# A four-layer transformer on eight cores: the head rebuilt with permutation matmuls, and a new order of the work

## Chip, cores and metric

One Trainium2 chip, eight cores. Every core computes 128 of the 2 x 512 output tokens, with no exchange between cores. The metric is the device time of the slowest core, in microseconds (us).

## What is computed

Seven attention stages in four layers, on x of (2, 512, 128), with 16 heads of 8. A core keeps all 512 tokens of its batch in four units of 128 tokens, because the third self-attention needs keys from all of them. The stages are SELF0 (full self-attention), CROSS0 (77 context tokens), WINDOW (windows of 64), TOPK16 (context attention over the 16 best keys), SELF2 (self-attention with rotary positions and a mask), CROSS2 and CROSS3. From SELF2 on a core needs queries of its own 128 tokens only.

```python
# layer 0, self-attention then context attention then MLP (layers 1 to 3 alike)
h = layernorm(x) * (1 + scale) + shift          # scale, shift, gate from silu(cond) @ W_mod
q, k, v = split(h @ W_qkv + b_qkv)
a = softmax(q @ k.T / sqrt(8)) @ v              # per head
x = x + gate * (a @ W_proj + b_proj)
...
# layer 1, context attention
top_s, top_i = top_k(scores, 16)
o = softmax(top_s) @ take(v, top_i)
```

## The kernel before

**Order.** `program` (line 302) is a planner: it takes the steps of each unit as streams, with costs from `steps` (227), dependences from `needs_of`, and ranks from the table `RANK`, and writes one order per engine (`PE_ORDER`, `DVE_ORDER`, `ACT_ORDER`, `POOL_ORDER`, `SP_ORDER`) and the PSUM bank of each product. The engines run these orders strictly, one instruction after another, with semaphores. Everything in the list `FIRST` (216) stands ahead of the planned part, on each engine in the same order. Where the planner sees TensorE idle it puts filler matmuls (`keep_warm`, 1339), on a zeroed tile `idle`.

**Head.** SP loads X, the columns, the modulation weights of layer 0, the identity and the first weights. DVE and POOL normalise the four units one by one: BN_STATS, BN_AGGR and an added epsilon on DVE (`spread`, 1058), a power on POOL (L825), xhat on DVE (L1105). DVE widens the conditioning (`acts_wide`, L1112), on which TensorE's modulation product (L1361) waits. TensorE turns xhat (L1321), ACT makes hT (L964), and TensorE computes k, q (L1379) and v for all 512 tokens at once.

**Query and key stacks.** Scores are computed in bf16, with each fp32 number split in three bf16 parts (ACT's first part L970, `split` 1069). Six products of parts are summed by stacking the parts over 96 partitions: QS holds 16 heads, KS 8 pairs of heads. Every part must move to other partitions, which DMAs do: `move_keys` (709, L714) and `move_queries` (717, L723), 12 for queries and 6 for keys, from SP and POOL. `stacks_placed` (1323) makes TensorE wait for all of them. The rows that hold zeros in QS are set once by memsets (L802, L1051).

**First stage.** For each unit, 64 products in all (16 heads, four units; "mx", L1411) give the scores only so that DVE can take their maximum (L1236). The maxima are split, turned ("mT", L1321), moved by ACT (L1004) and an SP DMA into three rows of QS (L776). Then the scores are computed again with the keys on the output partitions ("ex", L1539), ACT takes the exponential (L937), and "pv" (L1583) sums the values. The context's keys and values (L1513, L1517) and the second modulation are in `FIRST`, the gates (L1523, L1311) among the maxima.

**Top 16.** For a block of four rows of heads, DVE finds eight maxima (L1255), replaces them (L1261), finds eight more (L1267) and replaces these (L1083); POOL masks the exponentials (L838, L839).

**SELF2.** Each unit's rotated keys are split on DVE and moved by DMAs as above; unit 0 also moves queries ("qmove", POOL). The scores (L1421, L1422) wait for the stacks of all four units.

Of the kernel before, what the change touches and what calls it, by code (L numbers as in the profile page):

```python
# [33 lines left out]


# [18 lines left out]
Q_PART = [0, 0, 1, 1, 0, 2]  # L54
K_PART = [0, 1, 0, 1, 2, 0]

OF_FIRST = [i for i, part in enumerate(K_PART) if part == 0]
OF_LATER = [i for part in (1, 2) for i in range(len(K_PART)) if K_PART[i] == part]
H2 = H // 2
QK_ROWS = 2 * len(Q_PART) * D  # L60
# [21 lines left out]
FIRST_MODS = 2  # L82
# [28 lines left out]
ADA_FIRST = ADA_AT[1][0]  # L111
# [16 lines left out]
def prep(s, b):  # L128
# [5 lines left out]
    if s == SELF2:  # L134
        return norm + [(n, u) for n in (("k", "ks", "v") if b else ("k", "ks", "q", "qs", "v"))] + [("stack", u)] \
            + ([] if b else [("qmove", u)])
# [40 lines left out]
def probabilities_of(s, b):  # L177
# [20 lines left out]
def post(s, b):  # L198
# [7 lines left out]
    if s == NSTAGE - 1:  # L206
# [20 lines left out]
def steps(x):  # L227


    name, s = x[0], x[1][0] if x[0] not in ("gate", "kb") else None  # L230
# [9 lines left out]
    if name in ("q", "k") and s == WINDOW:  # L240
# [4 lines left out]
            "v": [("T", (0.4 if s == WINDOW else 0.22) * n), ("V", 0.3 * more)], "stack": [("V", 0.9 * more), ("P", 1.0), ("D", 3.5)],  # L245
            "qmove": [("P", 6.0), ("D", 2.0)],
# [15 lines left out]
def needs_of(stream):  # L262
# [4 lines left out]
    for x in stream:  # L267
        name, u = x[0], x[1]
        s, b = u if isinstance(u, tuple) else (None, None)
        before[x] = [last[n] for n in NEEDS.get(name, ()) if n in last]  # L270
        within[x] = []
        if name == "tk":
# [1453 lines left out]
```

## Time and profile before

| | |
|---|---|
| Time, median of 3 runs | 365.01 us (364.31 to 368.63) |
| Span of the profiled execution, slowest core | 363.1 us (the page gives no time of its own around it; cores 357.4 to 363.1) |
| Busy, PE / DVE / ACT / POOL | 296.4 / 220.0 / 190.9 / 99.0 us |
| Filler matmuls on PE (L1343) | 59.3 us in 225 instructions |
| Mean granted TensorE clock, slowest core | 0.925 |

The rows below name a start in us from the span's start, a duration, the engine, the line, the operation, output and inputs, shapes, and a count where rows were merged; in brackets the idle time before and what ended it. In a row of stretches stand, after its length, the busy time and number of instructions of PE, PEld (weight loads), DVE, ACT and POOL, then the granted TensorE clock as a share of 2.4 GHz, the mean busy share of the DMA engines, and GB/s. Fp32 matmuls show as two instructions each in the trace, and as one in the order.

### The profile page before, as it was taken

Reading aid. Unit: us, or ns where it says so; the run is one execution under the profiler, and the core shown is the slowest. Engines: PE = TensorE matmul, PEld = TensorE weight load, DVE = VectorE, ACT = ScalarE, POOL = GpSimd, SP = SyncE. Lnnn points to the kernel's source line nnn. Section 1 sums busy time; section 2 is a strip of 40 time slices with the busy share of each in tenths; the row PEclk is TensorE's granted clock in tenths of the full one; section 3 lists DMA queues with packets and bytes.
Section 4 is the critical chain, followed back from the end, with each engine's and each line's share of the span. In section 5 each row is a group of like instructions: output and inputs, shape, how many; then the busy total and the mean of one; then the engine's idle time right before and its main releaser. Section 6 shows DMA issues by size and latency. Waiting matters only on the chain.

```text
span 363.1 us, 7954 instructions; the slowest of 8 cores (357.4 to 363.1 us)
## 1 busy us (share of the span) xinstructions
PE 296.4 (82%) x2856; PEld 187.0 (52%) x2856; DVE 220.0 (61%) x860; ACT 190.9 (53%) x535; POOL 99.0 (27%) x145
## 2 busy tenths in 40 slices
PE   0395197999999999999999987856998299888786
PEld 0274042435445676887877644443676055544443
DVE  7634189959652466543586789999566446523232
ACT  3130001675788799599785745765343046517343
POOL 4753137001010111420122446357384300000110
PEclk9995588999999999999895999998799769999999
DMA  7448980000000000000000000000010200000000
GB/s 201 176 60 109 195 340 21 2 3 3 1 2 2 4 3 2 0 3 2 2 5 1 3 2 1 2 2 2 22 25 0 66 0 2 2 0 4 0 0 9
DMA packets 7513, 11.58 MB, mean 32 GB/s; under 512 B 3797, under 2 KB 6050, under 8 KB 7090
## 3 DMA queue, kind: packets, MB, share of 16 engines
q1 hardware_dynamic: 6360, 7.85, 9.6%
q10 hardware_dynamic: 522, 2.46, 1.9%
q0 software_dynamic: 592, 0.76, 1.1%
q8 instruction: 23, 0.38, 0.4%
q14 instruction: 16, 0.13, 0.1%
HBM read 8.40 MB, written 0.07 MB: 23 GB/s over the span
## 4 chain that ended last, share of the span: by engine, by line
PE 51%; DVE 24%; ACT 9%; DMA 5%; issue 5%; SPq 3%; POOL 2%; ACTq 0%; DVEq 0%; POOLq 0%
PE bank L1321 11%; PE outputs L1583 5%; PE bank L1539 5%; PE bank L1450 5%; DMA QS<-parts 4%; PE bank L1411 3%; PE bank L1343 3%; DVE left L1083 3%; DVE left L1261 3%; ACT PQ L1014 2%; PE bank L1502 2%; PE bank L1436 2%; PE bank L1488 2%; DVE top L1255 2%; SPq L723 2%
## 5 line engine op out<-in xcount | busy, mean ns | idle before, releaser
L825 POOL TENSOR_TENSOR rstd<-veps,half_neg 128x1 f32<-128x1 f32 x31 | 17.5, 565 | 168.6 <-DVE veps L1067 166.7
L1343 PE MATMUL bank<-idle 128*128 128x512 bf16 (+12 forms) x225 | 59.3, 343 | 3.3 <-DVE mmax L1236 1.7
L1236 DVE TENSOR_REDUCE mmax<-bank 128x1 f32<-128x512 f32 x64 | 40.5, 684 | 18.6 <-PE bank L1411 18.2
L1243 DVE TENSOR_REDUCE shift<-bank 128x4 f32<-128x308 f32 (+2 forms) x56 | 28.6, 519 | 34.6 <-PE bank L1450 17.3
L937 ACT ACTIVATE PT<-bank 128x512 f32<-128x512 f32 x64 | 36.8, 599 | 17.9 <-PE bank L1539 16.4
L1014 ACT ACTIVATE PQ<-bank,shift 128x77 f32<-128x77 f32 (+2 forms) x96 | 30.1, 395 | 26.3 <-DVE shift L1243 23.3
L1014 ACT ACTIVATE PQ_others<-bank,shift 128x77 f32<-128x77 f32 (+1 forms) x144 | 33.5, 336 | 7.8 <-DVE shift L1264 5.7
L1343 PEld LDWEIGHTS bank<-idle 128*128 128x128 bf16 x225 | 22.5, 104 | 26.2 <-DVE mmax L1236 7.3
L939 ACT ACTIVATE PT<-bank 77x512 f32<-77x512 f32 (+2 forms) x44 | 26.1, 593 | 18.6 <-PE bank L1321 18.5
L1411 PE MATMUL bank<-KS,QS 96*128 96x512 bf16 x64 | 23.7, 413 | 9.7 <-DMA QS<-parts 9.7
L1164 DVE COPY PT<-bank 77x512 f32<-77x512 f32 (+2 forms) x28 | 19.1, 684 | 16.9 <-PE bank L1321 16.5
L1321 PE MATMUL bank<-ident,PQ_others 128*77 128x128 f32 (+1 forms) x144 | 23.9, 298 | 6.2 <-POOL PQ_others L839 6.2
L1450 PE MATMUL bank<-KCB,QC 128*128 128x308 f32 x80 | 28.1, 451 | 0.3 <-ACT QC L990 0.3
L964 ACT ACTIVATE hT<-bank,M 128x128 f32<-128x128 f32 x27 | 11.8, 457 | 28.9 <-PE bank L1321 18.6
L1321 PE MATMUL bank<-ident,PQ 128*128 128x128 f32 (+2 forms) x144 | 24.4, 294 | 2.6 <-ACT PQ L1014 1.9
L838 POOL TENSOR_SCALAR left<-left 128x308 f32<-128x308 f32 x16 | 15.7, 981 | 38.3 <-DVE left L1083 27.1
L1583 PE MATMUL outputs<-PT,V 128*9 128x128 f32 x512 | 24.9, 275 | 0.7 <-ACT OG L950 0.7
L1539 PE MATMUL bank<-QS,KS 99*128 99x256 bf16 x128 | 23.9, 276 | 0.0
L1321 PEld LDWEIGHTS bank<-ident,PQ_others 128*77 128x77 f32 (+1 forms) x144 | 17.3, 145 | 11.8 <-POOL PQ_others L839 8.3
L1321 PEld LDWEIGHTS bank<-ident,PQ 128*128 128x128 f32 (+2 forms) x144 | 16.8, 147 | 11.8 <-ACT PQ L1014 7.6
L1321 PE MATMUL bank<-ident,xhat 128*128 128x128 f32 x50 | 14.6, 318 | 8.1 <-DVE xhat L1105 4.3
L1281 DVE TENSOR_TENSOR X<-bank,X 128x128 f32<-128x128 f32 x28 | 8.0, 289 | 19.1 <-PE bank L1502 11.6
(148 smaller groups left out, 559.9 us busy)
## 6 DMA issues: line engine op xcount, KB each, us to landing
W<-in_w SPq DMA_DIRECT2D x1, 1920.0 KB, 22.9
ada_then_heads<-in_ada ACTq DMA_DIRECT2D x1, 1408.0 KB, 9.4
Wg<-in_raw SPq DMA_DIRECT2D x1, 1088.0 KB, 16.5
rows<-in_row SPq DMA_DIRECT2D x1, 896.0 KB, 13.8
QS<-parts SPq DMA_DIRECT2D x12, 64.0 KB
context_then_hidden<-in_wc ACTq DMA_DIRECT2D x1, 512.0 KB, 10.3
rope<-in_rope SPq DMA_DIRECT2D x1, 512.0 KB, 17.4
KS<-parts SPq DMA_DIRECT2D x16, 32.0 KB, 2.1
```

The source lines that it names most:

```text
L937: act.activation(to, frm, ACT.Exp, scale=SCALE).then_inc(ready_by_scalar.sem, 1)
L939: act.activation(to, frm, ACT.Copy).then_inc(ready_by_scalar.sem, 1)
L1014: ins = act.activation(unturned(b, n)[:, k], src[:, k], ACT.Exp, bias=shift[:, b, n % slots, i:i + 1], scale=1.0 if s == TOPK16 else -1.0)
L1164: dve.tensor_copy(turned(x)[0:keys], bank(x)[0:keys, :])\
L1236: dve.tensor_reduce(mmax[:, b, t, h:h + 1], src[:, :], AX, ALU.max).then_inc(empty, 1)
L1243: dve.tensor_reduce(shift[:, b, n % PQ_SLOTS[b], 0:CB[s]], src[:, 0:CB[s] * KEYS[s]].rearrange("p (i k) -> p i k", i=CB[s]), AX, ALU.min)\
L1321: return pe.matmul(to, frm, eye[0:n, 0:n], start=True, stop=True, is_transpose=True)
L1343: pe.matmul(to[:, 0:n], idle[:, 0:P], idle[:, 0:n], start=True, stop=True)
L1411: ins = pe.matmul(to[:, :], QS[0:QK_ROWS, h, at:at + P], KS[0:QK_ROWS, h // 2, :], start=True, stop=True)
L1450: ins = pe.matmul(blocks[:, t], QC[:, b, t * P:(t + 1) * P], KCB[:, c % 2, n * HI[s]:(n + 1) * HI[s], :], start=not masked, stop=True, ski ...
L1539: ins = pe.matmul(to[:, at].rearrange("p (h q) -> p h q", h=2), KS[0:ROWS, h // 2, kt * P:(kt + 1) * P], QS[0:ROWS, h:h + 2, b * SH:(b + 1 ...
L1583: ins = pe.matmul(dst, V1[:, kt, v], p[:, 0:n], start=kt == 0, stop=kt == T - 1)
```

## The change

1. **Stacks by TensorE.** A constant tile `spread_out` of zeros and identities is the stationary operand that copies the rows of one pair of heads to their places among 96 partitions. Three bf16 matmuls (one per part) add up to one pair of KS or QS in a PSUM bank; ACT copies it out (KS once; QS twice, each time scaled by a column of 0 and 1, `odd_rows`, which leaves the rows of even or odd heads). This replaces all stack DMAs, in SELF0 (8 pairs each) and in SELF2 (24 matmuls per unit for keys, 24 for unit 0's queries, read out in halves by ACT and DVE). POOL no longer splits the keys: DVE splits k and q, with a fused first step out of PSUM.
2. **First LayerNorm batched.** One veps, one power on four columns, then four xhat; one hT of 512 columns on ACT.
3. **Modulation.** The first product covers one modulation (two columns of weights, 128 KB load) and reads `acts`, not `acts_wide`.
4. **Aside.** Values, second modulation, context, its keys and values and the gates leave `FIRST` and become a stream of the planner; so do stack pairs 1 to 7. The last six loads move from SP (behind the stack DMAs) to ACT's queue at the start.
5. **Planner.** New ranks, LAG 0, PV_LAG 3, MX_AHEAD 3. Fillers use `spread_out`. `gate_row` and `qkf` share memory with `left` and `OG`.

```diff
-FIRST = [x for both in zip(*(prep(SELF0, b) for b in range(NS))) for x in both]
-FIRST = FIRST[:2 * NS] + [("mod", 0)] + FIRST[2 * NS:] + [("k", BOTH), ("q", BOTH), ("cn",), ("stack", BOTH), ("cnx",),
-                                                          ("v", BOTH), ("mod", 1), ("cT",), ("ck",), ("kb", 0),
-                                                          ("cv",), ("kb", 1)]
+FIRST = [("ln", BOTH, 0), ("lnx", BOTH, 0), ("mod", 0), ("hT", BOTH, 0), ("k", BOTH), ("q", BOTH),
+         ("kstack", BOTH, 0), ("qstack", BOTH, 0)]
+
+STACKS = [(n, BOTH, pair) for pair in range(1, H2) for n in ("kstack", "qstack")]
+
+ASIDE = [("v", BOTH), ("mod", 1), ("cn",), ("cnx",), ("cT",), ("ck",), ("kb", 0), ("cv",), ("kb", 1)] \
+    + [("gate", i) for i in range(NGB)]
...
-PV_LAG = 2
+PV_LAG = 3
 TK_LAG = 2
-MX_AHEAD = 1
+MX_AHEAD = 3
...
-RANK = [[0.208, 0.276, 0.684, 0.919],
+RANK = [[0.416, 0.521, 0.741, 1.703],
...
-                if x == ("stack", BOTH):
-                    sp.wait_ge(first_part.sem, first_part[("k", BOTH)])
-                    move_keys(sp, x, OF_FIRST, s_ks)
-                    sp.wait_ge(first_part.sem, first_part[("q", BOTH)])
-                    sp.wait_ge(s_qzero, 2)
-                    for odd in range(2):
-                        move_queries(sp, x, 0, odd)
...
+            act.dma_start(rows[:, :], row_in.partition_broadcast(P)).then_inc(s_raw, 16)
+            act.dma_start(Wg[:, :], raw_in).then_inc(s_raw, 16)
+            act.dma_start(W[:, W_FIRST:W_SECOND], w_in[:, W_FIRST:W_SECOND]).then_inc(s_w1, 16)
+            act.dma_start(mask_u8[:, :], smask_in).then_inc(s_late, 16)
+            act.dma_start(rope[:, :, :], rope_in).then_inc(s_late, 16)
+            act.dma_start(W[:, W_SECOND:], w_in[:, W_SECOND:]).then_inc(s_w, 16)
...
+            def spreads():
+
+                pool.wait_ge(s_ident, 16)
+                pool.wait_ge(s_spread_q, 1)
+                for first, n in ((19, 3), (12, 2)):
+                    pool.tensor_copy(spread_out[:, first:first + n, :], ident[:, :].unsqueeze(1).broadcast_to([P, n, P]))\
+                        .then_inc(s_spread_q, 1)
+                pool.tensor_copy(identb[:, :], ident[:, :]).then_inc(s_identb, 1)
+                pool.wait_ge(s_identb, 1)
+                ones = KS[QK_ROWS:ROWS, :, :].bitcast(F32)
+                pool.memset(ones, TWO_ONES).then_inc(s_ones, 1)
...
+                if x == ("ln", BOTH, 0):
+                    pool.wait_ge(variance.sem, variance[x])
+                    pool.tensor_tensor(tokens_of(rstd), tokens_of(veps), half_neg[:, :], ALU.pow).then_inc(rstd_ready.sem, 1)
+                    spreads()
+                    constants()
...
+                if x[0] == "kstack" and x[1] == BOTH:
+                    act.copy(KS[0:QK_ROWS, x[2], :], src[0:QK_ROWS, :]).then_inc(empty, 1)
+                if x[0] == "qstack" and x[1] == BOTH:
+                    if x[2] == 0:
+                        act.wait_ge(s_odd, 1)
+                    for odd in range(2):
+                        ins = act.activation(QS[0:QK_ROWS, 2 * x[2] + odd, :], src[0:QK_ROWS, :], ACT.Identity,
+                                             scale=odd_rows[0:QK_ROWS, odd:odd + 1])
+                    ins.then_inc(empty, 1)
...
+                        for part in range(3):
+                            if n == 0 and part == 1:
+                                pe.wait_ge(done.sem, done[(key, BOTH)])
+                            ins = pe.matmul(to[0:QK_ROWS, :], spread(i, part, n),
+                                            parts[:, i, part, :, :].rearrange("p b q -> p (b q)"),
+                                            start=part == 0, stop=part == 2)
```

TensorE's order from the start, before (`idle` rows are fillers, "acts,ada_then_heads" the modulation, "KS,QS" the products for the maxima, "acts_wide" the gates):

```order
L1361 MATMUL bank<-acts,ada_then_heads 128x1 x4
L1321 MATMUL bank<-ident,xhat 128x128 x4
L1379 MATMUL bank<-hT,W 128x512 x2
L1376 MATMUL bank<-W,hT 128x128 x4
L1361 MATMUL bank<-acts,ada_then_heads 128x1 x16
L1321 MATMUL bank<-ident,ctx 128x77
L1321 MATMUL bank<-ident,ctx_hat 128x77 x2
L1513 MATMUL bank<-ctxT,context_then_hidden 128x77 x4
L1517 MATMUL bank<-context_then_hidden,ctxT 77x128 x4
L1411 MATMUL bank<-KS,QS 128x512 x4
L1523 MATMUL bank<-ada_then_heads,acts_wide 128x128 x8
L1411 MATMUL bank<-KS,QS 128x512 x5
```

and in the changed kernel ("parts,spread_out" are the stack matmuls):

```order
L1405 MATMUL bank<-acts,ada_then_heads 128x1 x2
L1371 MATMUL bank<-ident,xhat 128x128 x4
L1451 MATMUL bank<-hT,W 128x512 x2
L1422 MATMUL bank<-parts,spread_out 96x512 x6
L1483 MATMUL bank<-KS,QS 128x512 x4
L1422 MATMUL bank<-parts,spread_out 96x512 x3
L1483 MATMUL bank<-KS,QS 128x512
L1422 MATMUL bank<-parts,spread_out 96x512 x3
L1483 MATMUL bank<-KS,QS 128x512
L1422 MATMUL bank<-parts,spread_out 96x512 x6
L1483 MATMUL bank<-KS,QS 128x512 x5
```

Values, second modulation and context no longer stand ahead of the first maxima; three stack matmuls stand between groups of them.

ACT's order from the start, before:

```order
L918 DMA ada_then_heads<-in_ada 128x2816
L919 DMA context_then_hidden<-in_wc 128x1024
L926 ACT_TABLE_LOAD
L926 ACTIVATE unread<-cols 128x1
L964 ACTIVATE hT<-bank,M 128x128 x4
L970 ACTIVATE parts<-bank,cols 128x512
L972 ACTIVATE qkf<-bank,cols 128x512
L970 ACTIVATE parts<-bank,cols 128x512
L972 ACTIVATE qkf<-bank,cols 128x512
```

and in the changed kernel:

```order
L910 DMA rows<-in_row 128x1792
L911 DMA Wg<-in_raw 128x2176
L912 DMA W<-in_w 128x768
L913 DMA mask_u<-in_smask 128x512
L914 DMA rope<-in_rope 128x1024
L915 DMA W<-in_w 128x3840
L922 ACT_TABLE_LOAD
L922 ACTIVATE unread<-cols 128x1
L979 ACTIVATE hT<-bank,M 128x512
L950 ACTIVATE parts<-bank,cols 128x512 x2
L958 CAST KS<-bank 96x512
L963 ACTIVATE QS<-bank,odd_rows 96x512 x2
```

Six loads now stand ahead of hT, and three copies per pair of heads behind it.

DVE's order between the second and third search of the first unit in TOPK16 ("MAX top<-bank" begins a search; "BN_STATS" to "veps" is a LayerNorm's first part, "X<-bank,X" a residual add), before:

```order
L1264 TENSOR_SCALAR shift<-top 128x4
L1267 MAX top<-left 128x8 x4
L1272 RECIPROCAL rsum<-bank 128x16
L1273 TENSOR_TENSOR xhat<-bank,rsum 128x128
L1204 TENSOR_TENSOR rows<-bank,vrows 64x32x8
L1243 TENSOR_REDUCE shift<-bank 128x4 x2
L1164 COPY PT<-bank 64x512
L1243 TENSOR_REDUCE shift<-bank 128x4
L1255 MAX top<-bank 128x8 x4
```

and in the changed kernel:

```order
L1314 TENSOR_SCALAR shift<-top 128x4
L1317 MAX top<-left 128x8 x4
L1331 TENSOR_TENSOR X<-bank,X 128x128
L1191 COPY PT<-bank 64x512
L1094 BN_STATS stats<-X 128x6
L1097 BN_AGGR mv<-stats 128x2
L1100 TENSOR_SCALAR veps<-mv 128x1
L1331 TENSOR_TENSOR X<-bank,X 128x128
L1094 BN_STATS stats<-X 128x6
L1097 BN_AGGR mv<-stats 128x2
L1100 TENSOR_SCALAR veps<-mv 128x1
L1144 TENSOR_SCALAR xhat<-X,mv,rstd 128x128 x2
```

Two residual adds and two LayerNorm sets of other units now stand there, where values, window reductions and one output had stood. From the first search to the last replacement there are 318 instructions before and 341 in the changed kernel.

## Rows read from the trace of the kernel before

**Rows 1.** The page, its first row.

```profile
span 363.1 us, 7954 instructions; the slowest of 8 cores (357.4 to 363.1 us)
```

**Rows 2.** Table of stretches of the slowest core, all engines.

```profile
31.40:43.86 12.46, 2.79 (x14) 2.44 (x14) 0.88 (x4) 0.88 (x4) 4.47 (x2) 0.50 1.02 136
43.86:60.00 16.14, 14.06 (x55) 6.29 (x56) 13.79 (x25) 0.26 (x1) 8.96 (x16) 0.82 0.62 243
60.00:80.00 20.00, 19.44 (x206) 7.85 (x204) 17.50 (x40) 11.90 (x22) 1.37 (x2) 0.97 0.01 2
80.00:183.16 103.16, 100.35 (x1235) 66.87 (x1233) 56.65 (x159) 82.69 (x249) 12.35 (x25) 0.98 0.01 2
183.16:250.86 67.70, 56.38 (x604) 38.26 (x602) 60.64 (x439) 42.62 (x141) 30.20 (x38) 0.92 0.01 2
250.86:290.50 39.64, 29.00 (x221) 20.86 (x220) 22.94 (x98) 12.15 (x30) 21.80 (x32) 0.86 0.11 26
290.50:363.00 72.50, 61.04 (x468) 33.85 (x468) 28.06 (x58) 33.37 (x79) 2.57 (x5) 0.96 0.01 2
```

**Rows 3.** Timeline of the head: normalisation, POOL's constants, conditioning, hT.

```profile
4.68 2.47 POOL L825 TENSOR_TENSOR rstd<-veps,half_neg 128x1 f32<-128x1 f32 x4 [3.86 <-DVE veps L1067]
...
6.27 4.54 DVE L1105 TENSOR_SCALAR xhat<-X,mv,rstd 128x128 f32<-128x128 f32 x4
...
7.21 3.51 POOL L801 MEMSET KS<- 3x4096 bf16 x1
...
10.87 3.70 DVE L1112 COPY acts_wide<-acts 128x256 f32<-128x256 f32 x1
...
14.49 0.29 POOL L805 CAST identb<-ident 128x128 bf16<-128x128 f32 x1
...
17.01 1.51 ACT L964 ACTIVATE hT<-bank,M 128x128 f32<-128x128 f32 x4 [10.16 <-DVE M L1174]
```

**Rows 4.** Timeline: k and q products, ACT's first part, DVE's split.

```profile
18.57 3.78 PE L1379 MATMUL bank<-hT,W 128*128 128x512 f32 x4 [1.11 <-ACT hT L964]
...
20.68 0.69 ACT L970 ACTIVATE parts<-bank,cols 128x512 bf16<-128x512 f32 x1 [2.16 <-PE bank L1379]
...
23.69 0.72 DVE L1071 TENSOR_TENSOR qkf<-qkf,parts 128x512 f32<-128x512 f32 x1 [6.13 <-ACT qkf L972]
...
24.44 1.26 DVE L1072 CAST parts<-qkf 128x512 bf16<-128x512 f32 x1
```

**Rows 5.** Timeline of the DMA queue of SP: stack DMAs, one load.

```profile
23.47 7.90 SPq L723 DMA_DIRECT2D QS<-parts  x12
...
33.42 0.64 SPq L760 DMA_DIRECT2D rope<-in_rope  x1
```

**Rows 6.** The chain that ended last, in order of time: start, length, what.

```profile
30.75 13.02 DMA QS<-parts
```

**Rows 7.** DMA issues: size of each, time from issue to landing.

```profile
W<-in_w SPq DMA_DIRECT2D x1, 1920.0 KB, 22.9
```

**Rows 8.** Timeline of PE: prices of matmuls.

```profile
23.77 3.81 PE L1361 MATMUL bank<-acts,ada_then_heads 128*128 128x1 f32 x32
...
43.86 1.86 PE L1411 MATMUL bank<-KS,QS 96*128 96x512 bf16 x4 [9.68 <-DMA QS<-parts]
...
56.85 0.66 PE L1343 MATMUL bank<-idle 128*128 128x512 bf16 x3 [1.65 <-DVE mmax L1236]
...
268.77 1.16 PE L1502 MATMUL bank<-Wg,context_then_hidden 128*128 128x128 f32 x8
```

**Rows 9.** Table of stretches, fillers (L1343) alone: PE, PEld.

```profile
43.86:60.00 16.14, 5.59 (x17) 1.59 (x17) 0.82 0.62 243
60.00:80.00 20.00, 4.06 (x13) 1.12 (x12) 0.97 0.01 2
```

**Rows 10.** Groups of DVE, shapes apart, 182 to 290 us.

```profile
L1061 DVE BATCH_NORM_STATS2 stats<-X 128x6 f32<-128x128 f32 x11 | 3.2, 290 | 0.2
```

**Rows 11.** Timeline of PE at the first scores of SELF2.

```profile
290.53 0.58 PE L1421 MATMUL bank<-mask_q,identb 128*128 128x512 bf16 x1 [6.22 <-DMA KS<-parts]
```

More of the change, by code:

```diff
@@ L49 @@
 HB = [S // n for n in NQ]
[L54 to L58, printed above, removed]
+Q_PART = [0, 0, 0, 1, 1, 2]
+K_PART = [0, 1, 2, 0, 1, 0]
+SPREAD_SLOTS = 25
+SPREAD_AT = {"k": (0, 4, 6), "q": (19, 9, 14)}
+SPREAD_ONES = (0, 3, 5, 8, 12, 13, 19, 20, 21)
+assert all((SPREAD_AT[key][part] + product in SPREAD_ONES) == (of_product == part)
+           for key, of in (("q", Q_PART), ("k", K_PART)) for part in range(3) for product, of_product in enumerate(of))
+PRODUCTS = len(Q_PART)
 H2 = H // 2
+PAIRS_A_BANK = 4
 QK_ROWS = 2 * len(Q_PART) * D
@@ L135, in prep @@
         return norm + [(n, u) for n in (("k", "ks", "v") if b else ("k", "ks", "q", "qs", "v"))] + [("stack", u)] \
-            + ([] if b else [("qmove", u)])
+            + [(n, u, half) for n in (("kstack",) if b else ("kstack", "qstack")) for half in range(H2 // PAIRS_A_BANK)]
     if s != WINDOW:
@@ L187, in probabilities_of @@
     maxima = maxima_of(u)
-    if not b:
-        maxima[len(maxima) // 4:len(maxima) // 4] = [("gate", i) for i in range(NGB)]
     ends = [[("m", u, half), ("mT", u, half)] for half in range(2)]
-    half = len(maxima) // 2 + (b == 0)
+    half = len(maxima) // 2
     lead = maxima[:half] + ends[0] + maxima[half:half + MX_AHEAD]
@@ L293, in needs_of @@
             before[x] += [("pv", (SELF0, o), G - 1, T - 1) for o in range(NS)]
-        if name == "kb":
+        if name == "kb" and u >= 2:
             before[x] += [("tk", ((CROSS0, TOPK16)[u - 2], o), NBLOCKS[CROSS0] - 1) for o in range(NS)]
         if name == "tk" and s == SELF2:
-            before[x] += [("qmove", (SELF2, 0))] + [("stack", (SELF2, o)) for o in range(NS)]
+            before[x] += [("qstack", (SELF2, 0), 1)] + [("kstack", (SELF2, o), 1) for o in range(NS)]
         last[name] = x
@@ L325, in program @@
         banks[n % BANKS][1] = x
+    for x in FIRST:
+        whole[x] = 0.0
     table = ACT.Exp
@@ L375, in program @@
         if x[0] in ("gate", "onT", "ha", "kb") and k == 0:
[L376 to L379 removed]
+            events["P"].append((end + 0.6 * (x[0] == "gate"), x))
+        if e == "P" and x[0] in ("ln", "keep", "cn"):
             events["P"].append((start, x))
@@ L695, in mods_of, with tokens_of, spread, four @@
             return range(FIRST_MODS) if x == ("mod", 0) else range(FIRST_MODS, len(MODS))
+        def tokens_of(ap):
+            return ap.rearrange("p b t -> p (b t)")
+        def spread(i, part, pair):
+            at = SPREAD_AT["qk"[i]][part]
+            return spread_out[:, at:at + PRODUCTS, :].rearrange("p r c -> p (r c)")[:, pair::H2]
+        def four(stack, n, to, odd=None):
+            pairs = slice(n * PAIRS_A_BANK, (n + 1) * PAIRS_A_BANK)
+            heads_ = pairs if odd is None else slice(2 * pairs.start + odd, 2 * pairs.stop, 2)
+            return stack[0:QK_ROWS, heads_, to]
         def heads(ap):
```

357 lines of the change are left out of this document (191 added, 166 removed).

## The prediction

> **What bounds the kernel now.** I read four views, in this order: the page's first row, a table of stretches, the timeline of the first 60 us, and the chain of waits. The profiled execution spans 363.1 us [rows 1]. The median of the runs shown is 365.01 us, so 1.9 us lie around the span; I work on the span and add 1.9 at the end.
>
> The table of stretches [rows 2] splits the run at four events: the end of the issues that place the stacks (31.4), the first maximum matmul (43.86), the first top-16 search (183.16), and the first score matmul of the last self-attention (290.5). Up to 43.86 nothing of the sixteen-head first stage runs. From 60 to 183 TensorE is busy nearly all the time (19.44 of 20.00, 100.35 of 103.16): this is a stretch whose length is TensorE's work. In 183.16 to 250.86 DVE has 60.64 of 67.70 us: the searches bind. After that one chain is left and no engine is full. So a change that shortens the head gains what it takes out there, less what it puts into the stretch that TensorE fills and into the one that DVE fills.
>
> The timeline shows the head [rows 3, 4]. The four normalisations end at 6.27 + 4.54 = 10.81 us; acts_wide ends at 14.57; hT starts only at 17.01, ACT having waited 10.16 us for M. k and q are filled by 22.4, and 23.47 to 31.4 is SP issuing twelve small DMAs [rows 5], for whose data the chain then waits 13.02 us [rows 6]. That stretch has every engine nearly idle [rows 2].
>
> **The head, rebuilt.** Stats: the order has DVE do four BN_STATS, four BN_AGGR and one veps instead of twelve small instructions, so they end near where the old xhat began, 6.3. Pow: four took 2.47 us, 0.62 each [rows 3]; one with four columns lies between 0.62 and 2.47, and I take 0.7, nearer the single one, as the instruction count sets it: 7.0. Four xhat: the old ones lasted 4.54 us, in which POOL's memset of KS ran 3.51 us from 7.21 [rows 3]; without it 1.03, so 8.0. That memset moves behind POOL's three casts of the identity, and these now begin while xhat is due. A 128-column cast was 0.29, so 384, 256 and 128 columns are 0.87, 0.58 and 0.29 (estimate by columns). I let the first one in: 9.0. Free of them it is 8.0; behind all three and the halved memset 11.5.
>
> The row of xhat ended when POOL's memset ended. The Trainium skill, SBUF — State Buffer, "Who interferes with whom", says that a vector copy or tensor_scalar in a two-port mode and a GpSimd instruction lock each other out of a shared pair of ports for a whole instruction, and that the first to issue wins. By this rule each of the three casts can stand before one xhat, and the sum would be 9.7 instead of 9.0; without it, 8.0. This trace agrees on the memset (3.51 us of waiting).
>
> Then: M no longer waits for acts_wide, and its two matmuls stand first on TensorE. Transposes: 8 such fp32 instructions are 1.16 us at the high clock [rows 8]; at half clock four heads cost 1.2: 10.2. ACT's hT, 512 wide as parts is (0.69, [rows 4]), ends at 11.1 with two hops of 0.1. k: half of 3.78 plus its latency, 2.1: 13.2. ACT part 0.69: 13.9. DVE then splits k and q one after the other: 0.72 for each of three instructions (the cast was 1.26 beside POOL's work, so 1.8 us at most in excess for both), 2.1 each: 18.1. Two of the three stack matmuls at 1.86/4 = 0.46 each [rows 8]: 19.1. Two ACT copies of 0.69: 20.5. So the first maximum matmul starts at 20.5 instead of 43.86: **-23.4 us**. With the high clock and no collision it is 17 (-27), with all of them 26 (-18). What covers the added issues: six loads move to ACT's queue at up to 0.64 each (SP's rope load, [rows 5]), 3.8 us and a table load, in ACT's old idle 10.16 us before hT. Behind them on ACT stands hT, and all of the head waits for it.
>
> **Work put beside the first stage.** I counted both orders on TensorE between the first maximum matmul and the first search. Added: 42 stack matmuls at 0.22 (a 512-column one at the high clock, [rows 8]), 9.2; the second modulation, 36 instructions at 3.81/32 = 0.12, 4.3; value and context products and turns, 30 at 0.145, 4.4. Together 17.9. Gone from this side of the search, as units come in another order: 22 products or turns of 128 columns at 0.29, 6.4, and some 34 small ones at 0.07, 2.4. Net +9.1 on TensorE. Against it stand 5.59 + 4.06 us of filler matmuls up to 80 us [rows 9] and 2.6 us of idle [rows 2], because there DVE's maxima set the pace; the new order has stack matmuls where the fillers were. Cover for all 9.1 exists, but half of it lies before the stretch in which the extra work is done, so I take **+4.5**, between 0 and 9.1.
>
> DVE between its first and last search: the new order has 341 instructions where 318 stood, because other units' residual adds and LayerNorms (among them four more sets) now fall there. 23 at 0.29, the mean of one of them [rows 10], is 6.7 us. DVE's idle in that stretch is 7.1 us [rows 2], so I take half: **+3.4**, between 0 and 6.7. The same 6.7 us leave the stretch after, where DVE is 22.94 of 39.64 us busy and saves nothing for sure: 0.
>
> ACT: 24 copies of about 0.69 are new in the first stage, 16.6 us, where ACT had 11.90 of 20.00 us. It has room, but its queue is in order, and so are DVE's with the context steps: an exponential stands behind a copy that waits for a matmul. I take **+2**, between 0 and 6.
>
> **The last self-attention's stacks.** TensorE waited 6.22 us for KS<-parts [rows 11]. In its place come 24 matmuls of 128 columns for the last unit, at least 0.1 and at most 0.2 us each (half of a 512-column one at either clock), 2.4 to 4.8; one eviction of 0.69 and three hops; and two more DVE evictions of 0.69 ahead of the last split. That is 4.8 to 7.2: **0**, between -3 and +3. POOL's and SP's issues there free queues on which nothing late is waiting: 0. A deeper lag of the value sums by one item moves work inside stages: within the same bound.
>
> **Sum.** -23.4 + 4.5 + 3.4 + 2 + 0 = -13.5. 363.1 - 13.5 = 349.6; plus 1.9: **351.5 us**. About 2% (7.3 us) is what a measurement of this kernel tells from no change: 357.7 and 372.3.
>
> **Rivals.** (A) The gain is given back downstream. The first stage and the searches are full and take all of it: -23.4 + 9.1 + 6.7 + 2 = -5.6, 359.4 us. For it: 100.35 of 103.16 us busy. Against: fillers are part of that busy time, and the searches had 7.1 us of idle.
> (B) Everything is absorbed: -23.4, 341.6 us. For it: the fillers and idle are larger than the net 9.1. Against: both bound stretches would have to be packed without a gap.
> (C) Slower. ACT's issues block it. Nine loads now stand on one queue, and if it has no room for the last ones, ACT waits with hT behind them. The last load of before took 22.9 us to land [rows 7]; held as long from 5 us on, hT begins at 28 instead of 10.3, 17.7 later. -23.4 + 17.7 + 9.1 + 6.7 + 2 = +12.1: 377.1 us. It decides from a delay of 5.6 us (no gain) and 12.9 us (over 2% slower). Against it: SP issued the 1920 KB load and five others without a pause, at most 0.64 each.
>
> The Trainium skill, DMA: Bandwidth & Descriptors, "Issuing engines are not separate DMA queues", says that all issuing engines share the same 16 DMA engines, so moving loads to ACT saves issue time alone. By it, the six loads compete with the first weights from the start, and a queue of its own saves them nothing. The 22.9 us of the last load, with others in flight, agree.
>
> **How the numbers follow.** Forecast 0.62, A 0.17, B 0.13, C 0.05, anything else 0.03. The range runs from B past A to just short of no change (365): 341 to 363 us. Faster by over 2%: the forecast, B and the edge of A, 0.78; within 2%: the rest of A, 0.14; slower: C and the rest, 0.08.
>
> **What would show it.** Right: xhat ends at 8 to 11.5; the first maximum matmul at 17 to 26; the first search between 160 and 169; the last self-attention's first score at about 277; the stretch from there to the end as long as before, 72.5. Wrong: hT on ACT after 20 us (C); a first search later than 170, with ACT or DVE waiting on each other in 40 to 100 us (A); the search stretch longer than 75; the stack matmuls of the first stage at 0.4 us or more, which would make TensorE the bound of the maxima; a longer last chain.

## The result, and the profile after

Before 365.33 us (median of 20 runs, 363.63 to 368.63), after 367.77 us (20 runs, 365.16 to 382.84): ratio 1.0055, 95% interval [1.0033, 1.0077]. The forecast was 351.5 us, with a range of 341 to 363; the time lies above it. The head got nearly as short as forecast, and the whole run 0.5% longer. Some executions of any of these kernels fall into a slower state (the 382.84 us here, and the profiled execution of e3_old_ranks); the ratios leave them out.

The slowest core is another one in each run, so I compare events by their medians over the 8 cores. The column "dense" is the first experiment (e1), "best" is e6. A first and a last search are the first and the last instruction of the top-16 searches.

| us | before | after | dense | best |
|---|---|---|---|---|
| first maximum matmul starts | 44.0 | 22.6 | 22.2 | 20.6 |
| last maximum matmul starts | 105.3 | 95.5 | 96.3 | 94.5 |
| first top-16 search | 182.4 | 162.9 | 163.7 | 161.9 |
| last search | 250.2 | 240.7 | 241.2 | 239.5 |
| first score of the last self-attention | 288.9 | 291.2 | 274.9 | 273.2 |
| span | 361.2 | 363.1 | 346.2 | 344.4 |

By its differences: head -21.4, first stage (first to last maximum) +11.6, from there to the last search +0.3 (144.9 and 145.2), **last search to first score of the last self-attention +11.8** (38.7 and 50.5), the rest -0.4.

The page's first row, and the table of stretches of the slowest core cut at the same events (the columns are those of [rows 2]):

```profile
span 366.8 us, 8272 instructions; the slowest of 8 cores (361.1 to 366.8 us)
```

```profile
23.75:96.00 72.25, 71.22 (x656) 40.68 (x656) 50.90 (x115) 43.14 (x83) 16.95 (x23) 0.95 0.13 45
96.00:166.00 70.00, 67.64 (x830) 48.73 (x832) 36.81 (x110) 55.86 (x184) 10.28 (x21) 1.00 0.01 2
166.00:244.20 78.20, 64.95 (x716) 45.62 (x721) 68.08 (x469) 52.48 (x171) 34.86 (x46) 0.96 0.01 2
244.20:295.00 50.80, 48.62 (x325) 42.03 (x328) 24.84 (x87) 15.57 (x36) 10.86 (x13) 0.84 0.00 1
295.00:366.80 71.80, 58.79 (x472) 33.63 (x478) 27.98 (x58) 33.19 (x79) 2.56 (x5) 0.99 0.01 2
```

Read the fourth row against the one from 250.86 in [rows 2]. Before, TensorE had 29.00 of 39.64 us in it, 10.6 idle; now 48.62 of 50.80. A stretch that was a chain of waits has become one that TensorE fills, and weight loads (the instructions that put a stationary operand into the array) alone are busy for 42.03 us of it. The timeline of TensorE, ACT and DVE there shows with what:

```profile
252.74 8.55 PEld L1430 LDWEIGHTS bank<-parts,spread_out 128*96 128x96 bf16 x48
...
252.85 8.63 PE L1430 MATMUL bank<-parts,spread_out 128*96 128x128 bf16 x48
...
255.11 0.58 ACT L969 CAST KS<-bank 96x512 bf16<-96x512 f32 x1 [2.96 <-PE bank L1430]
257.23 0.69 DVE L1209 CAST KS<-bank 96x512 bf16<-96x512 f32 x1 [2.06 <-PE bank L1430]
259.40 1.26 ACT L974 ACTIVATE QS<-bank,odd_rows 96x512 bf16<-96x512 f32 x2 [3.71 <-PE bank L1430]
...
283.84 0.71 PE L1456 MATMUL bank<-hT,W 128*128 128x128 f32 x4
...
285.14 4.50 PE L1430 MATMUL bank<-parts,spread_out 128*96 128x128 bf16 x24
...
289.81 4.35 PE L1430 MATMUL bank<-parts,spread_out 128*96 128x128 bf16 x24
```

48 stack matmuls of the last self-attention take 8.63 us, one every 0.18; everything later in TensorE's order (the values and MLP products of other units) stands behind them, and ACT and DVE wait 2 to 3.7 us for each bank. 24 more stand between 271.66 and 276.9, and the last 48 between the last unit's projection (L1456) and the first score. The groups of weight loads, shapes apart (count | busy us, mean ns | idle before):

```profile
L1385 PEld LDWEIGHTS bank<-spread_out 128*128 128x128 bf16 x230 | 23.3, 104 | 17.7 <-issue 3.4 <-DVE mmax L1286 2.0 <-DVE PT L1191 0.7
L1430 PEld LDWEIGHTS bank<-parts,spread_out 128*96 128x96 bf16 x120 | 21.7, 273 | 0.5 <-DVE parts L1105 0.4
L1422 PEld LDWEIGHTS bank<-parts,spread_out 128*96 128x96 bf16 x48 | 11.2, 261 | 6.0 <-DVE parts L1105 2.9 <-ACT parts L950 0.6 <-issue 0.6
```

The fillers (L1385) load 128 columns of `spread_out` in 104 ns. The stack matmuls load 96 columns of the same tile in 261 to 273. What differs is the access pattern: `spread()` takes every eighth column (`[:, pair::H2]`), so its bf16 elements lie 16 bytes apart. Loads overlap one another in the trace, so a matmul can come more often than its load is long.

The head, of [rows 3] and [rows 4]:

```profile
6.41 2.28 ACTq L910 DMA_DIRECT2D rows<-in_row  x1
6.53 1.03 POOL L828 TENSOR_TENSOR rstd<-veps,half_neg 128x4 f32<-128x4 f32 x1 [5.71 <-DVE veps L1100]
...
7.52 0.85 POOL L802 CAST spread_out<-ident 128x384 bf16<-128x384 f32 x2
7.60 2.96 DVE L1136 TENSOR_SCALAR xhat<-X,mv,rstd 128x128 f32<-128x128 f32 x4 [1.22 <-POOL rstd L828]
...
8.67 1.80 POOL L807 MEMSET KS<- 3x2048 f32 x1
...
12.13 1.28 ACT L922 ACT_TABLE_LOAD   x1 [6.87 <-issue]
...
13.53 0.76 ACT L979 ACTIVATE hT<-bank,M 128x512 f32<-128x512 f32 x1
14.35 3.78 PE L1451 MATMUL bank<-hT,W 128*128 128x512 f32 x4 [2.62 <-ACT hT L979]
...
23.75 0.59 PE L1483 MATMUL bank<-KS,QS 96*128 96x512 bf16 x1 [1.44 <-ACT QS L963]
```

On this core xhat ends at 10.56, when POOL's memset does (10.47). hT starts at 13.53, though its transposes ended at 11.73: ACT was issuing loads until 12.1 and then loaded its table. The cores differ here. On cores 0, 1, 4 and 6 POOL's first cast starts 0.08 us ahead of xhat, and xhat lasts 2.95 or 2.96 us; on the other four xhat starts first and lasts 1.30 to 1.49, as on core 2:

```profile
7.25 1.49 DVE L1136 TENSOR_SCALAR xhat<-X,mv,rstd 128x128 f32<-128x128 f32 x4 [1.21 <-POOL rstd L828]
7.57 0.85 POOL L802 CAST spread_out<-ident 128x384 bf16<-128x384 f32 x2 [0.35 <-DMA ident<-in_ident]
...
12.68 0.76 ACT L979 ACTIVATE hT<-bank,M 128x512 f32<-128x512 f32 x1
```

There hT waits for ACT's own issues all the longer.

### The profile page after: what moved, and what is told of

It is laid out like the page before. It is cut to its first block and busy times, and to the rows that moved or that the text cites. A ratio compares the mean times of both kernels' runs of the same rounds, so it can differ in the third digit from the quotient of the medians.

```text
span 366.8 us, 8272 instructions; the slowest of 8 cores (361.1 to 366.8 us)
## 1 busy us (share of the span) xinstructions
PE 320.3 (87%) x3007; PEld 214.9 (59%) x3029; DVE 221.2 (60%) x869; ACT 207.1 (56%) x560; POOL 81.0 (22%) x123
## 5 line engine op out<-in xcount | busy, mean ns | idle before, releaser
L1385 PE MATMUL bank<-spread_out 128*128 128x512 bf16 (+13 forms) x211 | 53.3, 328 | 2.2 <-issue 1.2
L835 POOL TENSOR_TENSOR rstd<-veps,half_neg 128x1 f32<-128x1 f32 x27 | 15.2, 563 | 180.8 <-DVE veps L1100 180.4
L1286 DVE TENSOR_REDUCE mmax<-bank 128x1 f32<-128x512 f32 x64 | 41.4, 685 | 22.3 <-PE bank L1483 22.1
L1293 DVE TENSOR_REDUCE shift<-bank 128x4 f32<-128x308 f32 (+2 forms) x56 | 28.9, 520 | 28.8 <-PE bank L1522 17.3
L933 ACT ACTIVATE PT<-bank 128x512 f32<-128x512 f32 x64 | 36.5, 600 | 12.1 <-PE bank L1614 5.8
L1032 ACT ACTIVATE PQ_others<-bank,shift 128x77 f32<-128x77 f32 (+1 forms) x144 | 34.3, 329 | 12.1 <-DVE shift L1314 5.8
L1032 ACT ACTIVATE PQ<-bank,shift 128x77 f32<-128x77 f32 (+2 forms) x96 | 29.8, 399 | 16.4 <-DVE shift L1293 10.7
L1385 PEld LDWEIGHTS bank<-spread_out 128*128 128x128 bf16 x230 | 23.3, 104 | 17.7 <-issue 3.4
L935 ACT ACTIVATE PT<-bank 77x512 f32<-77x512 f32 (+2 forms) x44 | 26.0, 598 | 11.8 <-PE bank L1371 6.2
L1191 DVE COPY PT<-bank 77x512 f32<-77x512 f32 (+2 forms) x28 | 19.2, 685 | 13.4 <-PE bank L1371 11.7
L1371 PE MATMUL bank<-ident,PQ 128*128 128x128 f32 (+2 forms) x144 | 22.7, 281 | 3.8 <-ACT PQ L1032 3.2
L1371 PEld LDWEIGHTS bank<-ident,PQ 128*128 128x128 f32 (+2 forms) x144 | 15.6, 140 | 12.9 <-ACT PQ L1032 10.1
L1371 PEld LDWEIGHTS bank<-ident,PQ_others 128*77 128x77 f32 (+1 forms) x144 | 16.4, 141 | 10.7 <-POOL PQ_others L846 4.5
L989 ACT ACTIVATE hT<-bank,M 128x128 f32<-128x128 f32 x23 | 10.7, 467 | 20.9 <-PE bank L1371 19.9
L1430 PE MATMUL bank<-parts,spread_out 128*96 128x128 bf16 x120 | 21.9, 353 | 0.1
## 6 DMA issues: line engine op xcount, KB each, us to landing
context_then_hidden<-in_wc ACTq DMA_DIRECT2D x1, 512.0 KB, 13.9
```

What stands on the lines that cost most here:

```text
L933: act.activation(to, frm, ACT.Exp, scale=SCALE).then_inc(ready_by_scalar.sem, 1)
L935: act.activation(to, frm, ACT.Copy).then_inc(ready_by_scalar.sem, 1)
L1032: ins = act.activation(unturned(b, n)[:, k], src[:, k], ACT.Exp, bias=shift[:, b, n % slots, i:i + 1], scale=1.0 if s == TOPK16 else -1.0)
L1191: dve.tensor_copy(turned(x)[0:keys], bank(x)[0:keys, :])\
L1286: dve.tensor_reduce(mmax[:, b, t, h:h + 1], src[:, :], AX, ALU.max).then_inc(empty, 1)
L1293: dve.tensor_reduce(shift[:, b, n % PQ_SLOTS[b], 0:CB[s]], src[:, 0:CB[s] * KEYS[s]].rearrange("p (i k) -> p i k", i=CB[s]), AX, ALU.min)\
```

## The experiments

Theory W, formed from these groups: a stationary operand with its columns 16 bytes apart loads in 0.27 us, twice a dense one, and 120 such loads fill the stretch. Rival O: the new order of the instructions is what costs. Rival L: the loads on ACT's queue cost what the head lost. The "rival C" of the expectations below is not the prediction's: there it says that the number of these matmuls costs, whatever their loads.

**e1_dense: columns of a pair side by side.** The same values, laid out so that `spread()` is contiguous; the casts of the identity write them in that order.

```
-        spread_out = sb("spread_out", [P, SPREAD_SLOTS, P], BF16)
+        spread_out = sb("spread_out", [P, H2, SPREAD_SLOTS, P // H2], BF16)
...
-            return spread_out[:, at:at + PRODUCTS, :].rearrange("p r c -> p (r c)")[:, pair::H2]
+            return spread_out[:, pair, at:at + PRODUCTS, :].rearrange("p r m -> p (r m)")
```

> The spreading constant is laid out so that the 96 columns of one stationary operand lie side by side instead of 8 apart; everything else as in the changed kernel. Theory W (strided weight loads): the 120 stack matmuls of SELF2 come every 0.18 us because each of their weight loads takes 0.25 to 0.27 us; dense, a load takes about 0.10 and a matmul comes every 0.06 to 0.11 us, so the stretch from the end of the searches to the first SELF2 score shrinks by 8 to 13 us (from about 51) and the time by as much, to 355 to 360 us. Rival O (the new order of the units makes that stretch long): unchanged within 1 us. Rival C (it is the number of matmuls and their latency, not their weights): under 3 us.

350.77 us, ratio to before 0.9632 [0.9583, 0.9682]. The stretch from the last search to the first score is 33.7 us instead of 50.5, a gain beyond the 8 to 13 that I expected; all others stay within 1.2. The same 48 matmuls, and the groups of loads:

```profile
249.61 2.85 PE L1431 MATMUL bank<-parts,spread_out 128*96 128x128 bf16 x48 [1.00 <-DVE parts L1106]
```

```profile
L1431 PEld LDWEIGHTS bank<-parts,spread_out 128*96 128x96 bf16 x120 | 7.1, 123 | 2.1 <-issue 1.2 <-DVE parts L1106 1.0
L1423 PEld LDWEIGHTS bank<-parts,spread_out 128*96 128x96 bf16 x48 | 6.7, 151 | 8.6 <-DVE parts L1106 3.1 <-issue 3.1 <-ACT parts L952 0.6
```

0.06 us a matmul instead of 0.18. W holds, and order and work are unchanged, so O is not needed for the loss here. The 48 stack matmuls of the first stage (L1423) also load faster, but its length did not fall (72.9 and 74.1). They stream 512 columns each, and the loads hide beside that: from 22 to 96 us on core 0, first with the stride and then dense, 42 of them are busy for (PE, PEld)

```profile
22.00:96.00 74.00, 12.42 (x42) 9.56 (x42) 0.98 0.14 44
22.00:96.00 74.00, 13.45 (x42) 5.92 (x42) 0.95 0.12 40
```

The dense layout has a price in the head: POOL's two casts of the identity last 1.45 us instead of 0.85 and xhat beside them 3.55 instead of 2.96; the first maximum matmul did not come later for it (22.2 us dense, 22.6 with the stride).

**e2_first_part_only: 40 of the 120.** The strided layout kept, only the first of three parts stacked for the last self-attention.

```
-                            for part in range(3):
+                            for part in range(1):
```

> Leaves out 80 of the 120 stack matmuls of SELF2: only the first of the three bf16 parts is placed, with strided weights as in the changed kernel. Theory W and rival C alike: 80 matmuls at 0.18 us are 14.5 us of TensorE, of which the chain gets 8 to 14 back: 354 to 360 us, first SELF2 score at about 280 instead of 291. Rival O: no more than 2 us.

351.8 us, 0.9667 [0.9591, 0.9743]; the stretch 35.5 us. By another road the same: 80 strided matmuls away return 15.0 us (0.19 each). This run alone does not tell W from the number of matmuls; e1 does.

**e3_old_ranks: the ranks of before on the new streams.** `HOP`, `LAG`, `HASTE` and the `RANK` rows as before; the stacks' own ranks, which before did not have, stay.

```
-LAG = 0
-HASTE = 5.04
+LAG = 2
+HASTE = 3
```

> The changed kernel with the planner's ranks, haste, lag and hop of the kernel before. If the new order costs in the search stretch (rival O: 78 us there instead of 68), that stretch comes back to 68 to 72 us and the time falls by 5 to 10 us. If the order only moves work between stretches (theory W), first search later by 5 or more, the search stretch shorter by as much, the time within 3 us of the changed kernel's.

399.93 us, 1.0985 [1.092, 1.105]. The first stage takes 82.6 us instead of 72.9, the next stretch 99.1 instead of 67.4, the searches 76.2 instead of 77.8, and the stretch from the last search to the first score 45.1 instead of 50.5. Neither of my alternatives came: 32 us more in all. So going back to the old ranks does not bring the time back, though the stretch ahead of the first score is 5.4 us shorter with them. These ranks were made for other streams, so the run does not price the new order against the old one; that the loss needs no bad order is shown by e1.

**e4_loads_on_sp: six loads back on SP's queue.**

```
-            act.dma_start(rows[:, :], row_in.partition_broadcast(P)).then_inc(s_raw, 16)
+            sp.dma_start(rows[:, :], row_in.partition_broadcast(P)).then_inc(s_raw, 16)
```

and so for Wg, two parts of W, the mask and rope.

> The six late loads are issued by SP behind its five first ones instead of by ACT. Theory (ACT is held by its issues, 2.28 us for one of them): ACT's hT starts at about 11.9 instead of 13.5, the first maximum matmul 1.5 to 2 us earlier than in the changed kernel; the time falls by 0 to 2 us, as the stretches behind are full. If the issues held nothing: no difference.

365.34 us, 1.0025 [0.9996, 1.0054]; the interval overlaps that of the changed kernel. The first maximum matmul starts at 21.1 instead of 22.6. hT starts at 11.2 instead of 12.5 by the medians over the cores, and on all eight right when its transposes end, where it had waited 0.3 to 2.8 us more. On the slowest core:

```profile
7.07 2.95 DVE L1136 TENSOR_SCALAR xhat<-X,mv,rstd 128x128 f32<-128x128 f32 x4 [1.21 <-POOL rstd L834]
...
11.23 0.78 ACT L979 ACTIVATE hT<-bank,M 128x512 f32<-128x512 f32 x1 [3.17 <-PE bank L1371]
```

The issues on ACT did delay hT, by 1.5 us at the end of the head. hT behind the issues is what the prediction's rival C said, at a tenth of its price; that the queue had no room is not shown.

**e8_stride_two and e9_stride_four: the price by stride.** The pairs laid out in groups of 2 or of 4, so that the stationary columns lie 2 or 4 elements (4 or 8 bytes) apart.

```
+        spread_out = sb("spread_out", [P, H2 // 4, SPREAD_SLOTS, P // H2, 4], BF16)
...
+            return spread_out[:, pair // 4, at:at + PRODUCTS, :, :].rearrange("p r m t -> p (r m t)")[:, pair % 4::4]
```

> The stationary columns of every stack matmul lie 2 apart (4 bytes) instead of 8 (16 bytes, the changed kernel) or 1 (dense). Theory 1, any stride costs the same: a weight load of 0.25 to 0.27 us as with 8 apart, the stretch from the last search to the first score near 50 us, 366 to 368 us. Theory 2, the cost grows with the stride: loads between 0.13 and 0.2 us, the stretch 35 to 45 us, 351 to 362 us.

> The stationary columns of every stack matmul lie 4 apart (8 bytes). 2 apart cost nothing (0.12 us a load, as dense), 8 apart 0.27. If the price begins between 2 and 4: loads of 0.2 us or more, the stretch from the last search to the first score over 42 us, 358 us or more. If it begins between 4 and 8: loads of 0.12 us, 34 us there, 351 us.

351.33 us (0.9629 [0.9594, 0.9665]) and 354.48 us (0.9753 [0.9669, 0.9837]). The groups of loads of the last self-attention, 2 apart and then 4 apart:

```profile
L1431 PEld LDWEIGHTS bank<-parts,spread_out 128*96 128x96 bf16 x120 | 7.1, 124 | 1.8 <-DVE parts L1106 1.0 <-issue 0.8
```

```profile
L1431 PEld LDWEIGHTS bank<-parts,spread_out 128*96 128x96 bf16 x120 | 11.3, 185 | 1.5 <-issue 1.1 <-DVE parts L1106 0.4
```

| columns apart | bytes | mean load, ns | last search to first score, us | run, us |
|---|---|---|---|---|
| 1 | 2 | 123 | 33.7 | 350.8 |
| 2 | 4 | 124 | 34.0 | 351.3 |
| 4 | 8 | 185 | 37.9 | 354.5 |
| 8 | 16 | 273 | 50.5 | 367.8 |

Neither of my two alternatives for 4 apart came out clean: the price begins between 2 and 4, but at 185 ns it is short of the 200 that I had asked for, and the run lies between both. 4 bytes are free, 8 cost half as much again, 16 over twice as much.

The Trainium skill, SBUF — State Buffer, "Door 1: The DMA port swizzle", says that SBUF is read in lines of 16 bytes, that at least two accesses to one line are needed for full bandwidth, and that going to a new line costs; it counts 8 bf16 elements as how far one can stride for free. The loads agree in that 16 bytes apart, one element a line, is the dearest. They differ on where the cost starts: at 8 bytes apart two elements share each line, and the load was 185 ns instead of 123, and 8 elements apart, 273, was far from free. The measurement decides.

**e7_self2_by_dma: the stacks of the last self-attention by DMAs, as before.** Layout dense, the 120 matmuls and their evictions gone from the orders, the DMAs of before put back on SP and POOL.

```
+                if x[0] == "stack":
+                    old_keys_read(sp)
+                    sp.wait_ge(split_k.sem, split_k[x])
+                    move_keys(sp, x, OF_FIRST + OF_LATER[:1], s_ks)
```

> The dense kernel, but the stacks of the last self-attention are placed by DMAs on SP's and POOL's queues as in the kernel before, and its 120 stack matmuls and their copies are gone; the order of all else stays. It prices the matmuls in place of DMAs at this place when their weight loads are cheap. If the matmuls are the better way: from the last search to the first score 35 to 39 us instead of 33.7 with dense columns, the time 352 to 356 us. If they are no better than DMAs (the stretch is held by something else, as the attention of the image stage): 33 to 34.5 us there, and 349.5 to 351.5 us in all. With strided columns it was 50.5.

353.92 us, 0.97 [0.9665, 0.9735]. The stretch is 36.5 us, and 73.0 follow instead of 71.3. SP's queue and TensorE's first score:

```profile
258.89 15.11 SPq L789 DMA_DIRECT2D KS<-parts  x12
```

```profile
275.87 0.58 PE L1552 MATMUL bank<-mask_q,identb 128*128 128x512 bf16 x1 [5.94 <-DMA KS<-parts]
```

These rows are of core 2. That is the wait of [rows 11] again, 5.94 where it was 6.22. So matmuls in place of DMAs are worth 3.1 us at this place when their operand is dense (350.8), and cost 13.9 when its columns are 16 bytes apart (367.8); by the ratios to before it is 2.5 and 13. The intervals of the ratios of this run and e1 just overlap, their executions do not (353.33 to 354.47 us, and 349.45 to 350.84).

**e5_dense_loads_on_sp and e6_and_casts_after_xhat: better versions.** Dense with the edit of e4, and then also POOL waiting for the normalisations ahead of its casts:

```
+                    pool.wait_ge(normed.sem, normed[x])
                     spreads()
                     constants()
```

> The dense stationary columns with the six loads on SP's queue again. Additive theory: the two causes are separate, so the 15 to 17 us of the dense columns and the 1.3 to 2.4 us of the loads add: 348.5 to 349.5 us, the first maximum matmul near 21 us, ratio to the kernel before 0.955 to 0.96. Rival (the gain of the head is taken back by the order behind it): the first maximum matmul earlier by 1.5 us, the time that of the dense kernel, 350.8.

> As the run before it, and POOL waits for the four normalisations before it casts the identity and clears KS. Theory (POOL's casts and memset hold the normalisations back, 2.96 us where 1.0 would do): they end near 8.6 instead of 10.6 us and the first maximum matmul starts at 19.5, so 347.5 to 348.5 us. Rival (the identity is late instead: the copies of it that the stack matmuls need come after the split of q and k): the first maximum matmul at 21 us or later and no gain.

350.29 us, 0.9603 [0.9573, 0.9633], and **349.59 us, 0.9557 [0.9522, 0.9591]**: the best measured median of a kernel that leaves nothing out, 4.4% under before. The two intervals overlap, so what the wait adds isn't shown by the times; by the medians over cores the spans of one profiled execution each are 346.2, 345.1 and 344.4. If each edit gained about 1 us, it was less than I expected of it, and no more than that can be said. The head of the second:

```profile
7.25 1.11 DVE L1138 TENSOR_SCALAR xhat<-X,mv,rstd 128x128 f32<-128x128 f32 x4 [1.21 <-POOL rstd L836]
...
8.55 1.76 DVE L1080 CAST spread_out<-ident 128x256 bf16<-128x256 f32 x2
...
10.48 2.00 DVE L1086 COPY acts_wide<-acts 128x256 f32<-128x256 f32 x1
10.53 1.80 POOL L815 MEMSET KS<- 3x2048 f32 x1
...
14.30 0.75 DVE L1203 SCALAR_TENSOR_TENSOR OG<-bank,cols,parts 128x512 f32<-128x512 f32 x1
```

xhat takes 1.11 or 1.12 us on all eight cores; in the run before, with the same layout, it took 3.55 or more on five and 2.0 to 2.1 on three. But now DVE's cast stands beside POOL's casts (1.76, was 0.70 on those five) and acts_wide beside the memset (2.00, was 0.29), and the first split, ready at 13.2 when ACT's part is, starts at 14.30. The collision was moved, and most of its gain came back as delay (0.6 us left at the first maximum matmul).

The Trainium skill, SBUF — State Buffer, "Who interferes with whom", says that a GpSimd instruction and a DVE copy or tensor_scalar in a two-port mode hold each other out of shared ports for whole instructions. The rows agree: with POOL waiting, four normalisations last 1.11 us; beside its casts and memset in the changed kernel 2.95 or 2.96 on the four cores where POOL came first, ending with them.

**e10_few_in_first_stage: what the first stage pays for.** The kernel of e6, with 14 instead of 42 stack matmuls behind the first head pair; it leaves out two of the three parts there.

```
+                        last = 0 if n else 2
+                        for part in range(last + 1):
```

> The kernel with dense columns, the loads on SP's queue and POOL's wait, and of the 42 stack matmuls of the first stage behind the first head pair only the first part of each three (14 are left; 28 of 512 columns are gone, so those pairs' queries and keys are rounded). It tells what pays for the work put beside the first stage, which there is 73.9 us long from the first to the last maximum (61.3 before). If TensorE is the bound: 28 times 0.21 us, so 5.5 to 6 us shorter there, 68 us, and 343 to 344 us in all. If DVE's maxima or the in-order queues of ACT and DVE hold it and the matmuls lie in cover: 73 to 74 us and no change, 349 to 350 us.

347.92 us, 0.9561 [0.9485, 0.9638], which overlaps e6. First to last maximum 71.2 us instead of 73.9 (73.3 to 74.1 in e1, e5, e8 and e9). The first stage in the tables of core 0, of e6 and then of this one: all engines, and the stack matmuls alone (PE, PEld):

```profile
20.60:94.50 73.90, 72.69 (x725) 38.42 (x724) 53.80 (x126) 46.14 (x91) 16.94 (x23) 0.96 0.12 40
...
20.60:94.50 73.90, 12.07 (x42) 5.40 (x42) 0.96 0.12 40
```

```profile
20.40:92.00 71.60, 68.25 (x687) 34.57 (x686) 52.29 (x119) 45.29 (x88) 16.95 (x23) 0.93 0.16 55
...
20.40:92.00 71.60, 6.18 (x14) 2.22 (x14) 0.93 0.16 55
```

12.07 - 6.18 = 5.9 us of busy time went, 2.7 us of time. So neither theory as I put it: about half of such work is paid for, half lies in cover. For these matmuls that was the forecast's choice between its ends. What the other work put there costs was not separated.

## Why the prediction was wrong

**The step that failed: the last self-attention's stacks, "0, between -3 and +3"; it was +11.8 us.** Its count was wrong. I set only the last unit's 24 matmuls against the 6.22 us wait, as if all others were done by then. But all 120 lie behind the last search (252.8 to 294.2 us), on the engine that runs its order strictly: 72 stand ahead of the last unit's projection, and the third unit's 24 and the last 24 stand back to back between that projection and the first score. With the right count, 120 x 0.18 = 21.6 us of work (21.94 by the trace) against the 10.6 us that TensorE had idle there (29.00 of 39.64, [rows 2]) is +11.0. The fillers made no room: 8.85 us of them before and 8.24 after, although TensorE is full. With dense columns it is 120 x 0.06 = 7.2 us, which fits, and the waits for DMAs go: -5.0 measured (38.7 and 33.7).

The price, "at least 0.1 and at most 0.2 us each", held, but by luck. It was worked out from the columns that a matmul streams, and dense columns, where that reason should hold best, gave 0.06, below it. 0.18 came from the stride of the operand, which I read in the diff and did not price. The planner had not priced it either: its cost table (`steps`, L259 of the changed kernel) has 0.75 us for twelve such matmuls, 0.06 each, and twelve took 2.2.

**The head: -23.4 forecast, -21.4 came.** Stats 6.3 and 6.38; pow 7.0 and 7.56, as one with four columns took 1.03 us, not 0.7; xhat 9.0 and 10.56: POOL's second cast and its memset had started too, the case given for 11.5 (the same on four cores; on the other four it ended at 7.75 to 8.74, near the 8.0 without a collision). Transposes 10.2 and 11.73. hT 11.1 and 14.29, of which 1.8 us is ACT's queue; I had said that its 10.16 us of idle covers the issues, but that idle ended at 17 before and at 11.7 now, and one issue took 2.28 us on this core (0.45 to 1.24 on the others), not 0.64. k 13.2 and 16.4; part 13.9 and 17.15; first maximum 20.5 and 23.75 on this core. From the part on the steps took 6.6 us both in the forecast and in the trace.

**The work beside the first stage and in the searches: +9.9 forecast, +11.9 came** (206.2 and 218.1 from the first maximum to the last search). The sum held, its parts did not: +4.5 and +2 stood for the time up to the first search, where it was +1.9 (138.4 and 140.3), and +3.4 for the searches, where it was +10.0 (67.8 and 77.8), beyond my bound of 6.7. The row from 183.16 in [rows 2] ends at 250.86, just ahead of the last replacements; taken up to their end it is

```profile
183.16:251.90 68.74, 57.10 (x613) 38.47 (x611) 61.68 (x448) 43.65 (x143) 31.16 (x39) 0.93 0.01 2
```

So DVE has 21 more instructions there by the trace, 6.4 us, near the 23 and 6.7 of the forecast, and its idle grew from 7.1 to 10.1 us instead of hiding half of them. Two of its waits grew by 2.6 us each, while others shrank: the maxima (L1293) for TensorE, from 0.7 to 3.3, and xhat for POOL's power, which is new:

```profile
L1144 DVE TENSOR_SCALAR xhat<-X,mv,rstd 128x128 f32<-128x128 f32 x8 | 3.4, 426 | 2.7 <-POOL rstd L835 2.6
```

Why the first searches now start that much earlier against the rest, so that the stretch before is 9.7 us shorter and this one 10.0 longer, I argue from the counts (four more LayerNorms of other units lie behind the first search); no run took them out. Only the sum of the two matters for the time, and it is +0.3.

**Last stretch:** "as long as before" held, -0.4. **Rivals:** A (given back downstream, 359.4) came nearest in kind: up to the last search 11.9 of the head's 21.4 us were given back. No rival named the place of the rest. C's issues on ACT cost 1.5 us, far from the 5.6 at which it decides. **Signs:** the head, the first search and the last stretch came as said; the first score came at 291.2 instead of 277, and one sign of being wrong showed, the searches longer than 75 us (77.8).

## What to carry to other kernels

Work that replaces a wait must be counted over the whole stretch in which its engine runs it, not only behind the event that used to wait: all of its instructions times their price against the idle time of that engine there. When a matmul streams few columns, its weight load is its price: look at the byte stride of the stationary operand, and lay constants out so that it is dense. A profile shows this as a weight-load share near that of the stretch (42.03 of 50.80 us), and as two groups on one tile with different means. A planner needs the measured price as well.

## What the runs showed of the hardware

- The load of 96 bf16 stationary columns: 123, 124, 185 and 273 ns at 2, 4, 8 and 16 bytes apart. Beside 512 streamed columns the stride costs nothing that the first stage's length shows (72.9 and 74.1 us); beside 128 it sets the pace (0.18 and 0.06 us a matmul).
- The granted clock went with it. Over 241 to 291 us of core 0, about the stretch from the last search to the first score, it is 0.83 with 16 bytes, and 1.00 over the same stretch of the dense kernel. Where core 0 ran nothing on TensorE but 48 of those matmuls it is 0.68 (second row): 1.00, which is 2.4 GHz, up to 250 us, and 0.50, 1.2 GHz, from 250.5. The clock does not set their pace: 18 matmuls stand in 3.00 us at the one level and 28 in 4.70 at the other (third and fourth row), 6.0 a us both times. Other work pays for it: the same eight fp32 matmuls (L1576) take 2.08 us on core 6 where the clock is 0.50, and 1.16 where it is 1.00. The stack matmuls themselves are busy for 21.94 and 7.44 us in the two kernels, so 14.5 of the 16.8 us between them is this work, if all of it is on the path (an estimate); the other 2.3 are the clock and waits, which no run separates.

```profile
241.00:291.00 50.00, 47.18 (x304) 40.49 (x307) 26.43 (x87) 13.62 (x32) 8.89 (x13) 0.83 0.00 1
247.00:255.30 8.30, 8.30 (x48) 8.30 (x48) 2.92 (x10) 1.84 (x3) 0.00 (x0) 0.68 0.01 3
247.00:250.00 3.00, 3.00 (x18) 3.00 (x18) 2.23 (x9) 0.58 (x1) 0.00 (x0) 1.00 0.03 5
250.50:255.20 4.70, 4.70 (x28) 4.70 (x28) 0.69 (x1) 1.26 (x2) 0.00 (x0) 0.50 0.00 2
```

The dense kernel:

```profile
241.60:275.00 33.40, 29.91 (x313) 23.51 (x306) 25.43 (x90) 14.51 (x35) 11.25 (x14) 1.00 0.00 1
```

- One DMA issue on ACT (rows, a broadcast to 128 partitions, 896 KB) held the engine's queue for 2.28 us on core 6 and for 0.45 to 1.24 on the others; on core 6 the other issues took 0.36 to 0.76.
- Who starts first mattered where POOL's casts and DVE's xhat meet. In the changed kernel, on the four cores where POOL's cast started 0.08 us ahead, xhat took 2.95 or 2.96 us, on the four where xhat started first 1.30 to 1.49. A small lead is not always enough: on core 2 of the dense kernel xhat started 0.09 us ahead and took 3.75.
